# A last search split between ScalarE and VectorE, and edge scores masked by VectorE instead of TensorE, in a graph kernel

**Trace summary.** One profiled execution on the slowest core, in us unless ns is written; L12 is line 12 of the kernel. 1 busy time (PEld: TensorE's weight loads), 2 busy tenths in 40 slices (PEclk: granted clock), 3 DMA queues, 4 the chain that ended last, 5 costly groups with the idle time before them and its releaser, 6 DMA issues. The chain is left out here.

```text
span 4101.8 us, 41817 instructions
## 1 busy us (share of the span) xinstructions
PE 3071.6 (75%) x14330; PEld 2114.4 (52%) x14330; DVE 3651.9 (89%) x4924; ACT 2989.3 (73%) x3969; POOL 360.4 (9%) x430
## 2 busy tenths in 40 slices
PE   5567778787687875288687877968789246988888
PEld 4356656566565664135354443534445244666666
DVE  6999999999999997899999999999989675666666
ACT  6999999999999921799999999999991022222232
POOL 2000000000000000000000000000000063322222
PEclk8689989899898987699898998989899678999999
DMA  2112122221221220311111111111111052122221
GB/s 85 59 51 95 51 70 75 70 83 53 79 75 61 84 69 16 128 55 32 41 43 32 44 34 43 34 39 39 38 45 39 11 176 97 59 82 92 78 78 47
DMA packets 108901, 254.26 MB, mean 62 GB/s; under 512 B 11984, under 2 KB 47888, under 8 KB 105360
## 3 DMA queue, kind: packets, MB, share of 16 engines
q1 hardware_dynamic: 89968, 224.32, 17.0%
q10 hardware_dynamic: 18720, 27.27, 1.8%
HBM read 217.47 MB, written 34.08 MB: 61 GB/s over the span
## 5 line engine op out<-in xcount | busy, mean ns | idle before, releaser
L658 DVE SCALAR_TENSOR_TENSOR s_dump<-s_rows,s_mid 128x3327 bf16<-128x3327 f32 x684 | 2518.2, 3682 | 0.7 <-issue 0.2
L608 ACT ACTIVATE s_adump<-s_rows,s_mid 128x3327 bf16<-128x3327 f32 (+1 forms) x304 | 933.6, 3071 | 9.9
L613 ACT ACTIVATE s_adump<-s_rows,s_mid 128x3327 bf16<-128x3327 f32 (+1 forms) x304 | 930.0, 3059 | 5.6 <-ACT s_xa_out L506 2.8
L806 PE MATMUL bank<-x,s_slab 128*128 128x512 f32 x1352 | 620.3, 612 | 0.0
L849 PE MATMUL bank<-hb,s_wT 128*128 128x256 f32 x1352 | 358.8, 410 | 126.0 <-ACT s_wT L497 126.0
L849 PE MATMUL bank<-xab,s_wT 128*128 128x256 f32 x1352 | 350.5, 404 | 115.7 <-ACT s_wT L497 115.7
L806 PEld LDWEIGHTS bank<-x,s_slab 128*128 128x128 f32 x1352 | 267.4, 198 | 319.4 <-issue 313.3
L1228 ACT ACTIVATE e_wh<-bank 128x512 f16<-128x512 f32 (+1 forms) x182 | 102.4, 565 | 445.8 <-PE bank L1327 445.7
L497 ACT ACTIVATE s_wT<-bank 128x512 f32<-128x512 f32 (+1 forms) x364 | 201.2, 553 | 285.5 <-PE bank L838 285.5
L838 PE MATMUL bank<-ident,s_rows 128*128 128x128 f32 x1352 | 224.6, 292 | 171.6 <-DVE s_rows L678 171.6
L849 PEld LDWEIGHTS bank<-hb,s_wT 128*128 128x128 f32 x1352 | 259.6, 203 | 176.8 <-ACT s_wT L497 82.1
(11 more groups left out here) (171 smaller groups left out, 4646.2 us busy)
## 6 DMA issues: line engine op xcount, KB each, us to landing
s_slab<-adjT_dram SPq DMA_DIRECT2D x104, 448.0 KB, 3.9
e_adj<-adjR_dram SPq DMA_DIRECT2D x26, 1664.0 KB, 7.1
s_slab<-adjT_dram SPq DMA_DIRECT2D x104, 384.0 KB, 3.5
strip<-adjR_dram SPq DMA_DIRECT2D x52, 448.0 KB, 3.5
strip<-adjR_dram SPq DMA_DIRECT2D x52, 384.0 KB, 3.3
su_d<-s_su_out ACTq DMA_DIRECT2D x26, 256.0 KB, 2.1
zu_d<-s_zu_out ACTq DMA_DIRECT2D x26, 256.0 KB, 2.0
sx_d<-s_sx_out ACTq DMA_DIRECT2D x26, 256.0 KB, 2.0
```

Of the source, the lines that this page charges most:

```text
L608: nc.scalar.activation(adump[:], row(g, 2), ACT.Sign, bias=st(mid, g, 2), accum_out=cnt[:]).then_inc(S["a_eval"], 1)
L613: nc.scalar.activation(adump[:], row(g, 2), ACT.Relu, bias=st(mid, g, 2), accum_out=gap[:]).then_inc(S["a_eval"], 1)
L658: nc.vector.scalar_tensor_tensor(out=dump[:], in0=row(g, r), scalar=st(mid, g, r), in1=row(g, r), op0=ALU.is_gt, op1=ALU.mult, accum_out=s ...
L806: ins = nc.tensor.matmul(acc, slab[:, i % NSLAB, j - PIECES[p], :], s_op[:, j, 0:SN], start=False, stop=(j == NT - 1))
```

**Timings so far.**

| what | value |
|---|---|
| time, median of 3 (lowest, highest) | 4098.3 us (4093.86, 4099.82) |
| the profiled execution's own time / its span | 4103.59 us / 4101.8 us |
| VectorE, TensorE, ScalarE, GpSimd busy | 89%, 75%, 73%, 9% |
| step 0: search of the last group / from its end to the next block | 1451.0 to 1611.3 us / to 1657.7 us |
| step 1: search of the last group / last matmul after it | 3087.2 to 3245 us / 3271.4 us |
| `phase_edges` | from about 3425 us to the end |
| in the edges: start of one L1318 matmul to the start of the next instruction of TensorE | 0.21 us |

**Computes.**

```python
# first layer, for s in range(2)
logits = (Xa @ W1) @ W2 @ (Xa @ W3).T
A  = softmax over the kept entries of each row      # kept: top entries up to mass 0.9
Xf = Rf @ Xf;  Xb = Rb @ Xb;  Xa = A @ Xa
Z  = Z + Xf @ U1[s] + Xb @ U2[s] + Xa @ U3[s]
# second layer
e = h @ h.T                                         # h = x @ edge_w
e = jnp.where(adj > 0, e, -9e15)
edge_att = jax.nn.softmax(e, axis=1)
output = adj * (node_att * edge_att) @ (x @ weight) + bias
```

**Change tried.** In each step's last group ScalarE does 10 of the 19 rounds of tile 1. VectorE does the 19 rounds of tile 0 by itself, cuts it, takes the threshold of tile 1 over and does the other 9 rounds. TensorE computes a beat's logits ahead of its transposes, `sweep` is given out in halves, and the last group's two tiles are taken one after the other, each with its item. In the edges the penalty matmul is gone: VectorE adds the penalty as it takes the bank and reduces over the whole row afterwards. The sum of residual and bias goes to GpSimd, the stores and residual loads to ScalarE's queue.

```diff
@@ layer_step, scalar @@
+                r, rounds = (1, FIRST_PART) if g == LAST else (2, BISECT)     # FIRST_PART = 10
+                begin(g, r)
+                for it in range(rounds):
...
+            for b in range(2 * FIRST_PART, 2 * BISECT):
+                fill(LAST, b)
+            for r in roles(LAST):
+                for b in range(APART + 1):                                     # APART = 14
+                    fill_end(r, b)
@@ layer_step, vector @@
+            def alone(it):
+                n = BISECT * LAST + it
...
+                    dve.wait_ge(mid_ready[0], n)
+                nc.vector.scalar_tensor_tensor(out=dump[:], in0=row(LAST, 0), scalar=st(mid, LAST, 0), in1=row(LAST, 0),
+                                               op0=ALU.is_gt, op1=ALU.mult, accum_out=st(mass, LAST, 0)).then_inc(mass_done[0], 1)
+                judge(LAST, it, 0)
+                move(LAST, it, 0)
...
+            begin(LAST, 0)
+            rounds = 2 * BISECT - FIRST_PART
+            for b in range(2 * BISECT):
+                for e in due(b, 0, 2 * BISECT, rounds):
+                    if e < BISECT:
+                        alone(e)
+                    if e == BISECT - 1:
+                        cut(LAST, 0)
+                        scale(3 * LAST)
+                        take_over()
+                    if e >= BISECT:
+                        go_on(FIRST_PART + e - BISECT)     # one round of tile 1, as alone
+                    if s == 0 and e == rounds - 3:
+                        row_sums(LAST)
+                    if s == 0 and e == rounds - 2:
+                        row_rates(LAST)
+                between(LAST, b)                           # low_parts of the group before among it
+            cut(LAST, 1)
+            scale(3 * LAST + 1)
@@ layer_step, tensor @@
+                    if g + 1 < TRIPLES:
+                        loads = len(roles(g + 1))
+                        for n in due(b, 34 - 9 * loads, 34, NCH * loads):
+                            logits(3 * NCH * (g + 1) + n)          # was behind transposes, attend and items
...
-                        for i in due(b, first, BEATS - 1, NPIECE * len(roles(g))):
-                            sweep(3 * NPIECE * g + i)
+                    for i in due(b, first, BEATS - 1, 2 * NPIECE * len(roles(g))):
+                        sweep(3 * NPIECE * g + i // 2, i % 2)
+            for r in roles(LAST):
+                t = 3 * LAST + r
+                for b in range(APART + 1):
+                    for q in due(b, 0, NGRP, NGRP):
+                        transposes(NGRP * t + q)
+                    for q in due(b, 1, 1 + NGRP, NGRP):
+                        attend(NGRP * t + q)
+                    if s == 0:
+                        item(t, b - 9)
@@ phase_edges @@
-                nc.vector.tensor_scalar(em[:, t % 3, ch * CH:ch * CH + w], psL[n % 2][:, 0:w], 1.0, None, ALU.mult, ALU.max,
-                                        accum_out=mx[:, t % 3, ch:ch + 1]).then_inc(S["lg_free"], 1)
+                nc.vector.tensor_tensor(em[:, t % 3, cols], psL[n % 2][:, 0:w], pen[:, t % 2, cols], ALU.add).then_inc(S["lg_free"], 1)
...
-                nc.vector.tensor_reduce(nb[:, t % 3:t % 3 + 1], mx[:, t % 3], AX.X, ALU.max, negate=True).then_inc(S["nb_ready"], 1)
+                nc.vector.tensor_reduce(nb[:, t % 3:t % 3 + 1], em[:, t % 3, 0:N], AX.X, ALU.max, negate=True).then_inc(S["nb_ready"], 1)
...
-                nc.tensor.matmul(bank, identb[:], pen[:, t % 2, cols], start=False, stop=True).then_inc(S["lg_done"], 1)
...
-                nc.vector.tensor_tensor(xr[:, u], xr[:, u], bias[:], ALU.add).then_inc(S["xr_ready"], 1)
+                nc.gpsimd.tensor_tensor(xr[:, t % 2], xr[:, t % 2], bias[:], ALU.add).then_inc(S["xr_ready"], 1)
```

More of the change, by code:

```diff
@@ L37 @@
 BEATS = 2 * BISECT + 2
+LAST = TRIPLES - 1
+FIRST_PART = 10
+APART = 14
 MARGIN = 2.0 ** -19
@@ L315, in load_order @@
 def load_order(g):
-    return [r for r in (2, 0, 1) if r in roles(g)]
+    return [r for r in ((1, 0) if g == LAST else (2, 0, 1)) if r in roles(g)]
 def home(g, r):
-    return 3 * (g % 2) + (r + g // 2) % 3
+    return 3 * (g % 2) + (2 - r if g == LAST else (r + g // 2) % 3)
 def rate(it):
@@ L349, in layer_step @@
     USES = []
-    for g in range(TRIPLES):
+    ITEMS = ("turn", "su", "zu", "qk") if s == 0 else ()
+    for g in range(LAST):
         USES += [("quad", NGRP * (3 * g + r) + q) for r in roles(g) for q in range(NGRP)]
-        if s == 0:
-            USES += [(kind, 3 * g + r) for r in roles(g) for kind in ("turn", "su", "zu", "qk")]
+        USES += [(kind, 3 * g + r) for r in roles(g) for kind in ITEMS]
+    for r in roles(LAST):
+        USES += [("quad", NGRP * (3 * LAST + r) + q) for q in range(NGRP)]
+        USES += [(kind, 3 * LAST + r) for kind in ITEMS]
     PLACE = {use: v for v, use in enumerate(USES)}
@@ L465, in exponent, with begin @@
                                      accum_out=st(Z, g, r)).then_inc(S["exp_done"], 1)
[L467 to L470, removed]
+            def begin(g, r):
+                act.wait_ge(S["exp_done"], LOADS.index((g, r)) + 1)
+                nc.scalar.activation(st(target, g, 2), st(Z, g, r), ACT.Copy, scale=2.0 * P_NUC).then_inc(S["a_begun"], 1)
+                nc.scalar.activation(st(mid, g, 2), st(Z, g, r), ACT.Copy, scale=-LEAST * 2.0 ** LOG_STEP).then_inc(S["a_begun"], 1)
                 act.wait_ge(S["a_begun"], 2 * (g + 1))
@@ L563, in high_parts, with item @@
                 nc.scalar.activation(q16[:], bank_of("qk", t)[:, P:2 * P], ACT.Copy).then_inc(S["q_high"], 1)
+            def item(t, after):
+                if after == 1:
+                    columns(t)
+                if after == 2:
+                    send_columns(t)
+                if after == 3:
+                    mixed(t)
+                if after == 4:
+                    send_mixed(t)
+                    mixed_attended(t)
+                if after == 5:
+                    send_attended(t)
+                    high_parts(t)
             def fill(g, b):
@@ L575, in fill @@
                 for k in due(b, 12, 32, 2):
-                    if g < TRIPLES and k < len(roles(g)) - 1:
+                    if k < len(roles(g)) - 1:
                         swept(3 * g + k)
@@ L579, in fill @@
                     for r in roles(g - 1):
[L580 to L592, removed]
+                        item(3 * (g - 1) + r, b - TURN - STRIDE * r)
                 if g + 1 < TRIPLES:
@@ L596, in fill, with fill_end @@
                         exponent(3 * (g + 1) + when.index(b))
+            def fill_end(r, b):
+                t = 3 * LAST + r
+                if b == 0 and r == 0:
+                    swept(3 * LAST + len(roles(LAST)) - 1)
+                for q in due(b, 1, 1 + NGRP, NGRP):
+                    evacuate(NGRP * t + q)
+                if b == 9:
+                    attended(t)
+                if s == 0:
+                    item(t, b - 9)
             act.wait_ge(S["rows_zero"], 1)
@@ L602, in _ @@
             for g in range(TRIPLES):
-                if 2 in roles(g):
-                    begin(g)
-                for it in range(BISECT):
+                r, rounds = (1, FIRST_PART) if g == LAST else (2, BISECT)
+                begin(g, r)
+                for it in range(rounds):
                     n = BISECT * g + it
-                    if 2 in roles(g):
-                        nc.scalar.activation(adump[:], row(g, 2), ACT.Sign, bias=st(mid, g, 2), accum_out=cnt[:]).then_inc(S["a_eval"], 1)
-                        sides(g, n)
+                    nc.scalar.activation(adump[:], row(g, r), ACT.Sign, bias=st(mid, g, 2), accum_out=cnt[:]).then_inc(S["a_eval"], 1)
+                    sides(g, n)
                     fill(g, 2 * it)
-                    if 2 in roles(g):
-                        act.wait_ge(S["a_eval"], 2 * n + 1)
-                        nc.scalar.activation(adump[:], row(g, 2), ACT.Relu, bias=st(mid, g, 2), accum_out=gap[:]).then_inc(S["a_eval"], 1)
+                    act.wait_ge(S["a_eval"], 2 * n + 1)
+                    nc.scalar.activation(adump[:], row(g, r), ACT.Relu, bias=st(mid, g, 2), accum_out=gap[:]).then_inc(S["a_eval"], 1)
                     fill(g, 2 * it + 1)
[L615 to L618, removed]
+                    settle(g, it)
+            for b in range(2 * FIRST_PART, 2 * BISECT):
[3 more added lines that the diff above has]
+                    fill_end(r, b)
             if s == 0:
@@ L670, in move, with take_over, go_on @@
                 nc.vector.tensor_scalar(st(mid, g, r), st(hit, g, r), rate(it)[1], st(mid, g, r), ALU.add, ALU.mult).then_inc(mid_ready[r], 1)
+            def alone(it):
+                n = BISECT * LAST + it
+                if it == 0:
+                    dve.wait_ge(begun[0], 2 * (LAST + 1))
+                    dve.wait_ge(mass_done[1], n)
+                else:
+                    dve.wait_ge(mid_ready[0], n)
```

(146 more changed lines are left out.)

**Forecast.** VectorE's search was taken to bound each step's last group, and TensorE to be busy 21.7 of a tile's 24 us in the edges. The terms 28 + 12 + 22 + 25 + 75 = 162 us gave 3938 us, range 3895 to 3985.

**Effect.**

| | before | after |
|---|---|---|
| time, median of 4 runs (lowest, highest) | 4099.06 us (4093.86, 4099.89) | 3919.47 us (3916.46, 3920.7) |
| span of the profiled execution | 4101.8 us | 3914.6 us |

The account below looks back on a forecast made before the run.

Parts of the forecast that it names:

- the edges: Edge stage, 24 tiles: each falls from 24 us to 20.5 to 21 without penalty matmul and VectorE's residual sum; about 75 us.
- the two last searches: Last groups of both steps: 28 us per step from the split search, plus 12 from what follows in step 1; step 0 given 22.
- The middle groups: Middle groups of the steps: early logits and half sweeps take half of VectorE's 57 us wait for logits; 25 us.
- The lone rounds: Last group's search: VectorE does 28 rounds at about 4.2 us, 118 us against 146, saving 28 us per step.
- Step 0's last search and its tail: Step 0's last group: tail stays nearly whole, VectorE may wait some microseconds for row_sums; 22 us.
- Step 1's last search and its tail: Step 1's last group: TensorE handles tile 0 during tile 1's search, so about half the 30 us tail goes; 40 us in all.
- The way to slower: VectorE's additions held behind GpSimd's product, edge tile 26 us, lone rounds stall in both steps: 4120 us; slower 0.02.

**Why the prediction came out right, and which terms were off.**

3938 us was forecast and 3919.5 us measured. The direction held and the range held. The sum of 162 us was 18 us short, and it came that close because two errors partly cancelled: the edges gave 32 us more than their term, and the two last searches, alone in the kernel before, 47.4 us where 62 us had been added up. (162 us taken from the 4098.3 us of before is 3936, not 3938; that slip is too small to matter.)

**The main cause.** 107 of the 180 us come from the edges (with the changed edges alone in the kernel before it took 3995.6 us against 4103.0 us), and 86 us are gained by moving one instruction away from VectorE. GpSimd multiplies 3328 columns in 7.2 us per tile, and VectorE's addition of residual and bias, 256 columns, started while that ran. Of its 26 records 24 started so, and each of these ended 0.3 us behind the product, most after 5.84 us; the two that found no product running took 0.41 us. One of the 24 with its product, and one of the two:

```profile
3801.88 7.23 POOL L1208 TENSOR_TENSOR e_rows<-e_rows,e_adj 128x3328 f32<-128x3328 f32 x1 [16.79 <-ACT e_rows L1214]
3803.54 5.84 DVE L1257 TENSOR_TENSOR e_xr<-e_xr,e_bias 128x256 f32<-128x256 f32 x1
...
4087.43 0.41 DVE L1257 TENSOR_TENSOR e_xr<-e_xr,e_bias 128x256 f32<-128x256 f32 x1
```

Meanwhile nobody took TensorE's score banks. With that addition alone moved to GpSimd, where it takes 0.73 us, the kernel was 85.7 us faster and TensorE was busy in 200.00 of 200 us.

The Trainium skill, "SBUF — State Buffer", section "SBUF: two separate sides", has it that VectorE and GpSimd share one pair of ports, that a VectorE operation with both inputs in SBUF contends for it with a GpSimd operation that reads SBUF, and that the loser waits to the end. The trace agrees, with 5.8 us against 0.41 us. It agrees on the other side as well: VectorE's new penalty additions, one input of which is in PSUM, took 0.68 us for 512 columns inside and outside the product's span.

**The edges, forecast 75 us, measured 107 us.** The step was "24 us now, 20.5 to 21 us after, over 24 tiles". Both ends were mis-sized. The 24 us were read from one quiet window; the average over 19 tiles was 24.58 us, as three of them ran at a granted clock of 0.93 or 0.94 and took 26 to 27 us, and some waited longer. And a tile after takes 20.04 us, TensorE's bare work, with 0.08 us of it idle. The shares were off too. The penalty matmul had been put at 1.5 us per tile; once the stall was out, taking it away was worth 1.14 us, 21.18 against 20.04 us. Taken away alone, with the stall in place, it made a tile at full clock 1.7 us shorter, but in 19 of 22 tiles TensorE now ran at 0.93 and took 24.1 us again, so that the kernel gained 9.3 us in all. What waits and the slower tiles cost was put at about 1.5 to 2 us per tile, and was 3.4 us: 24.58 us before, 21.18 us with the residual sum alone moved to GpSimd.

**The middle groups, forecast 25 us, measured 25.8 us** with TensorE's new order alone in the kernel before. That half of the 57 us for which VectorE waits for logits would go was a guess that came out: with the order alone 26.5 us of them went, in the whole change 31 us.

**The lone rounds, forecast 4.2 us, measured 4.22 us.** VectorE does 28 of them, 118 us, and not 38 at 3.85 us, 146 us, which is the 28 us of each step.

**Step 0's last search and its tail, forecast 22 us, measured 13.1 us** between the two traces. That the tail would stay nearly whole was right: 48.4 us against 46.4 us, since the first tile's transposes waited for the last `low_parts` at 1587.5 us. That VectorE would wait "some microseconds" for row sums was right as well, 4.5 us. Missed were 8.9 us ahead of the first `low_parts`. ScalarE's ten rounds lie between its evacuations of TensorE's banks, for which TensorE waited 24.3 us ahead of the first item of the group before, where it had not waited at all. So it reached that item at 1537.9 us, and not at 1509.7 us as before, while VectorE came for it at 1538.4 us. TensorE's new order has a part in it: with the search split alone and the old order this wait of VectorE was 4.9 us. That fewer rounds on ScalarE would shorten it is not shown.

**Step 1's last search and its tail, forecast 40 us, measured 36.1 us.** The rounds gave their 28 us. The tail gave 8 us and not 12: TensorE was still in its sweeps until 3161.3 us, so it took tile 0 only then, and began the second tile at 3176.6 us, 2.7 us after VectorE had cut it.

**The way to slower** was that the penalty additions would be held up behind GpSimd's product like the residual sum. They were not, as said above; 4120 us had rested on that. Its other half, lone rounds that stall behind TensorE in both steps, came true in step 0, with 8.9 and 4.5 us, and not in step 1, where VectorE waited for nothing.

**What to carry to other kernels.**

When a small operation takes many times its length, look at what the other engines run at its end, not at its operand: here 0.4 us of work on VectorE cost 86 us, and moving that one instruction brought them. Work removed from an engine that still waits can be lost again to a lower clock: the penalty matmul gave 9 us alone and about 22 us, with the stores, once the stall was out. Before such a run is explained by its waits, compare tiles at the same granted clock. Size a stage by its average over many periods and not by one quiet window, and bound its time after by the busy time of the engine that will be full.

**What the runs showed of the hardware that was not expected.**

- Behind a wait TensorE fell to half its clock, and not in every tile. With the penalty moved alone it stood idle from 3713.8 to 3716.1 us, and behind that ran at 0.50, the lower of its two levels (1.2 and 2.4 GHz), until about 3720 us:

```profile
3714.00:3716.00 2.00, 0.00 (x0) 0.00 (x0) 1.80 (x6) 0.47 (x1) 0.00 (x0) 1.00 0.15 49
3716.00:3718.00 2.00, 1.93 (x6) 0.75 (x7) 1.80 (x4) 0.00 (x0) 0.00 (x0) 0.65 1.00 235
3718.00:3720.00 2.00, 2.00 (x10) 1.32 (x9) 0.69 (x1) 0.00 (x0) 0.00 (x0) 0.50 0.90 359
```

- What decides whether it falls is not shown. Over 3600 to 3800 us TensorE was busy 177.5 us at a clock of 0.98 in the kernel before, 181.5 us at 0.94 with the penalty moved alone, 185.4 us at 1.00 with the stores moved alone, and 200 us at 1.00 with the sum moved alone. In the kernel before, the tile below took 26 us at 0.93, and the next one 24 us at 1.00:

```profile
3642.00:3668.00 26.00, 22.96 (x153) 15.70 (x152) 16.64 (x28) 6.91 (x9) 7.23 (x1) 0.93 0.22 75
```

- The two edits that each free the loop do not add: 35.5 us for the stores and 85.7 us for the sum, with 9.3 us for the penalty, make 130.5 us one by one, and 107.4 us together.
